# Row maxima of attention scores: one VectorE reduction with three results in place of two with one

## The edit

The two reductions of the second bank become one over 384 elements seen as three blocks of 128 keys, with three results a head: one for queries 0 to 127 and two partial ones for queries 128 to 255. `nmax` has a fourth row for the extra result, and its rows change places: row 0 is now queries 256 to 370. Before a half is split, one operation takes the minimum (the values are negated) of rows 2 and 3 for its 8 heads, and VectorE waits for its end on a new semaphore. The transposition takes the rows in the new order.

```diff
--- before.py
+++ after.py
@@ -166,7 +166,8 @@
         rstd = sb("rstd", [128, NT])
         resid = sb("resid", [128, B * NT, D])
         V = [sb(f"V{p}", [128, NT, H, VW]) for p in range(2)]
-        nmax = sb("nmax", [128, NT, H])
+
+        nmax = sb("nmax", [128, NT + 1, H])
         nm_res = sb("nm_res", [128, NT, HH])
         nm_parts = sb("nm_parts", [128, NT, PARTS, HH], BF16)
         nmT = sb("nmT", [PARTS * HH, TP], BF16)
@@ -281,7 +282,7 @@
         stack_in = [sem(f"stack_in{i}") for i in range(2)]
         v_mm_ready = sem("v_mm_ready")
         mxa_ready, mxb_ready, mxa_done, mxb_done = sem("mxa_ready"), sem("mxb_ready"), sem("mxa_done"), sem("mxb_done")
-        nm_chain, nmt_ready, = sem("nm_chain"), sem("nmt_ready")
+        nm_chain, nmt_ready, nm_joined = sem("nm_chain"), sem("nmt_ready"), sem("nm_joined")
         nmax_in = [sem(f"nmax_in{i}") for i in range(2)]
         ex_ready, exp_done, masked = sem("ex_ready"), sem("exp_done"), sem("masked")
         pv_ready, raw_ready, rawt_ready, rden_ready = sem("pv_ready"), sem("raw_ready"), sem("rawt_ready"), sem("rden_ready")
@@ -663,7 +664,7 @@
                     pe.wait_ge(nm_chain, 8 * m + 4 * half + 4)
                     for t in range(NT):
                         mm = pe.transpose(w.bitcast(BF16)[0:PARTS * HH, 128 * t:128 * (t + 1)],
-                                          nm_parts[:, t, :, :].rearrange("p a h -> p (a h)"), ident_bf[:])
+                                          nm_parts[:, (t + 1) % NT, :, :].rearrange("p a h -> p (a h)"), ident_bf[:])
                     mm.then_inc(nmt_ready, 1)
 
                 def transpose_o(c):
@@ -1155,10 +1156,10 @@
 
                 def maxima(m, h):
                     dve.wait_ge(mxa_ready, H * m + h + 1)
-                    nc.vector.tensor_reduce(nmax[:, 2, h:h + 1], mx[:, 0, 0:T], AX.X, ALU.max, negate=True).then_inc(mxa_done, 1)
+                    nc.vector.tensor_reduce(nmax[:, 0, h:h + 1], mx[:, 0, 0:T], AX.X, ALU.max, negate=True).then_inc(mxa_done, 1)
                     dve.wait_ge(mxb_ready, H * m + h + 1)
-                    nc.vector.tensor_reduce(nmax[:, 0, h:h + 1], mx[:, 1, 0:128], AX.X, ALU.max, negate=True)
-                    nc.vector.tensor_reduce(nmax[:, 1, h:h + 1], mx[:, 1, 128:384], AX.X, ALU.max, negate=True).then_inc(mxb_done, 1)
+                    nc.vector.tensor_reduce(nmax[:, 1:NT + 1, h], mx[:, 1, 0:384].rearrange("p (a c) -> p a c", a=3), AX.X, ALU.max,
+                                            negate=True).then_inc(mxb_done, 1)
 
                 def conv_evac(t):
                     n = NT * f + t
@@ -1196,10 +1197,13 @@
                 def split_maxima(m, half):
 
                     n = 8 * m + 4 * half
-                    src = nmax[:, :, half * HH:(half + 1) * HH]
+                    heads = slice(half * HH, (half + 1) * HH)
+                    src = nmax[:, 0:NT, heads]
                     dve.wait_ge(mxa_done, H * m + (half + 1) * HH)
                     dve.wait_ge(mxb_done, H * m + (half + 1) * HH)
+                    nc.vector.tensor_tensor(nmax[:, 2, heads], nmax[:, 2, heads], nmax[:, 3, heads], ALU.min).then_inc(nm_joined, 1)
                     wait(dve, nmt_ready, 2 * m + half)
+                    dve.wait_ge(nm_joined, 2 * m + half + 1)
                     nc.vector.tensor_copy(nm_parts[:, :, 0, :], src).then_inc(nm_chain, 1)
                     dve.wait_ge(nm_chain, n + 1)
                     nc.vector.tensor_tensor(nm_res[:], src, nm_parts[:, :, 0, :], ALU.subtract).then_inc(nm_chain, 1)
```

## The computation

```python
scores = jnp.einsum('bhki,bhqi->bhkq', k, q) / math.sqrt(HS)
mask = jnp.arange(n)[:, None] <= jnp.arange(n)[None, :]
scores = jnp.where(mask, scores, jnp.float32(NEG_INF))
prob = jax.nn.softmax(scores, axis=2)
combined = jnp.einsum('bhkq,bhkl->bhql', prob, v)
```

## Where the time went without the edit

| | |
|---|---|
| time of the profiled execution | 724.96 us |
| its span | 723.2 us |
| TensorE (PE) matmuls busy | 601.4 us (83%) |
| VectorE (DVE) busy | 512.8 us (71%) |
| GpSimd (POOL) busy | 413.2 us (57%) |
| ScalarE (ACT) busy | 275.4 us (38%) |
| chain that ended last, by engine | PE 48%, DVE 15%, POOL 13%, issue 6%, ACT 3% |

### Profiler output for the unedited kernel

The page is one execution under the profiler, slowest core; times in us unless marked ns, Lnnn a source line. Parts: engine busy times, 40 slices in busy tenths (PEclk is TensorE's granted clock), DMA queues, the critical chain, the costliest instruction groups (busy, mean ns, idle before and its releaser), DMA issues.

```text
span 723.2 us, 14242 instructions
## 1 busy us (share of the span) xinstructions
PE 601.4 (83%) x4020; PEld 434.0 (60%) x4020; DVE 512.8 (71%) x1844; ACT 275.4 (38%) x601; POOL 413.2 (57%) x643
## 2 busy tenths in 40 slices
PE   5857998998988889889988699988999999999000
PEld 4633655755656557557555466767788888888000
DVE  4356775785866857867867546587877888888495
ACT  1301354454453443544554345434344444443000
POOL 5320354544966948838758256545676666655375
PEclk9877999999999999999999889999999999999555
DMA  5263606628157165283389233435695555552695
GB/s 164 66 143 79 131 13 140 182 62 184 59 118 162 57 151 123 63 175 91 92 185 341 65 106 81 123 92 161 191 281 161 176 159 149 157 158 72 255 412 198
DMA packets 65500, 104.50 MB, mean 144 GB/s; under 512 B 13544, under 2 KB 52407, under 8 KB 65041
## 3 DMA queue, kind: packets, MB, share of 16 engines
q1 hardware_dynamic: 48673, 73.96, 38.8%
q0 software_dynamic: 11840, 24.98, 10.2%
q10 hardware_dynamic: 4912, 4.65, 2.1%
HBM read 60.21 MB, written 44.95 MB: 145 GB/s over the span
## 4 chain that ended last, share of the span: by engine, by line
PE 48%; DVE 15%; POOL 13%; issue 6%; ACT 3%; DMA 1%; SPq 0%; POOLq 0%; DVEq 0%
PE ex L831 13%; PE pv L845 7%; PE work L817 4%; PE pv L614 4%; POOL expert_rows L1511 4%; POOL total L1609 3%; PE mx L831 3%; PE work L650 3%; DVE nmax L1158 2%; PE mx L839 2%; POOL P L1522 2%; POOL rstd L1544 2%; PE work L630 1%; PE ex L600 1%; DVE nmax L1161 1%
## 5 line engine op out<-in xcount | busy, mean ns | idle before, releaser
L1595 POOL DMA_INDIRECT results<-scaled,place_i x108 | 105.4, 976 | 65.9 <-issue 50.6
L900 ACT ACTIVATE P<-ex 128x742 f32<-128x742 f32 x128 | 100.8, 787 | 45.0 <-PE ex L602 43.3
L1511 POOL DMA_INDIRECT expert_rows<-n,row_i x96 | 101.8, 1061 | 20.5 <-issue 19.9
L831 PE MATMUL ex<-w,rowsT 128*128 (+1 forms) x432 | 111.6, 381 | 1.0 <-ACT rowsT L1022 0.7
L1522 POOL TENSOR_SCALAR_AFFINE_SELECT P<-P 128x256 f32<-128x256 f32 x128 | 52.4, 409 | 65.2 <-ACT P L900 64.2
L1158 DVE TENSOR_REDUCE nmax<-mx 128x1 f32<-128x371 f32 x128 | 68.9, 538 | 21.2 <-PE mx L585 20.8
L845 PE MATMUL pv<-w,hiddenT 128*128 (+1 forms) x264 | 79.1, 382 | 0.2 <-DVE scaled L1404 0.2
L831 PEld LDWEIGHTS ex<-w,rowsT 128*128 128x128 f32 x432 | 73.7, 190 | 7.5 <-issue 1.7
L1022 ACT ACTIVATE rowsT<-work 128x256 f32<-128x256 f32 x132 | 50.6, 383 | 62.0 <-PE work L817 60.4
L1365 DVE COPY hiddenT<-mx 128x128 f32<-128x128 f32 x132 | 38.4, 291 | 45.1 <-PE mx L839 44.7
L1544 POOL TENSOR_TENSOR rstd<-mv,neg_half 128x1 f32<-128x1 f32 (+1 forms) x48 | 27.9, 581 | 60.2 <-DVE mv L1232 58.4
(11 more groups left out here) (207 smaller groups left out, 1312.6 us busy)
## 6 DMA issues: line engine op xcount, KB each, us to landing
rows<-expert_rows SPq DMA_DIRECT2D x108, 134.5 KB
yc<-results SPq DMA_DIRECT2D x24, 512.0 KB, 10.8
qk_scratch<-qkp SPq DMA_DIRECT2D x16, 576.0 KB, 4.1
Qs<-qk_scratch SPq DMA_DIRECT2D x96, 96.0 KB, 3.2
w<-w_in SPq DMA_DIRECT2D x3, 2176.0 KB
Ks<-qk_scratch SPq DMA_DIRECT2D x16, 288.0 KB, 4.8
Ks<-qk_scratch SPq DMA_DIRECT2D x16, 192.0 KB, 5.2
expert_rows<-n SPq DMA_DIRECT2D x24, 128.0 KB
```

The costliest lines, as they stand in the source:

```text
L831: mm = pe.matmul(hid_place(j), rowsT[:, j % 2, 128 * c:128 * (c + 1)], w13[:, c, bass.ds(expert[n], 1), :].rearrange("p a h -> p (a h)") i ...
L900: nc.scalar.activation(P[:, h % 8, :, :], ex[:, :, 0:T], ACT.Exp).then_inc(exp_done, 1)
L1511: nc.gpsimd.indirect_dma_start(out=expert_rows, out_offset=bass.IndirectOffsetOnAxis(ap=row_i[0:ROWS[t], n:n + 1], axis=0), in_=n2[0:ROWS[ ...
L1595: nc.gpsimd.indirect_dma_start(out=results, out_offset=bass.IndirectOffsetOnAxis(ap=place_i[:, u:u + 1], axis=0), in_=scaled[:, u, :], in_ ...
```

## Forecast, written ahead of the run

The prediction took no single engine to bound the attention steps, the chain passing between GpSimd, TensorE and VectorE. With 2.2 to 3.2 us removed and 1.6 added, it forecast 723.2 us, range 720.5 to 726.0.

## Timing with the edit

New time over old: 1.0051, so slower.

The changed kernel takes 726.19 us, the median of 14 runs (724.75 to 730.06), against 723.2 us before (14 runs, 720.88 to 724.37; the 3 runs that were known ahead had 724.25). The medians lie 3.0 us apart; the ratio, which is taken over all runs and not from the medians, is 1.0051, with a 95% interval of 1.0035 to 1.0066: about 3.7 us slower, where about 1 us faster was forecast.

The account below looks back on a forecast made before the run.

Parts of the forecast that it names:

- the price of the join: Ahead of the split: about 0.20 us per link on the chain, 8 at step heads, about 1.6 us added.
- The cost of a reduction: VectorE's maxima: 384 elements take about 552 ns, advancing the chain about 0.47 instead of 0.54 us, saving 0.07 a head.
- How often the saving counts: Attention steps: the cheaper reduction counts only for heads with maxima on the chain, some 31 of 128, 2.2 us removed.
- those of the first steps: Heads of the first attention steps, which the chain does not reach: may add up to 1 us of saving.
- The way to slower that was named: Attention steps: saving mostly lost behind GpSimd or TensorE, all 16 joins paid, 3.2 us more, 727.5 us; chance of slower 0.17.

## Review

### Why the prediction was wrong

**Main cause.** The change made the kernel 0.51% slower (ratio 1.0051, 1.0035 to 1.0066) because of the join. The join is the operation of 0.17 us that takes the minimum of the two partial results, with a wait for its end, ahead of the split of each half of the heads. In the second half's case it stands at the start of a step (one sequence's turn in the pipeline, about 50 us), where TensorE is already waiting for VectorE. In the full steps it lengthens that wait from 0.54 to 0.82 us, and in 5 of the 7 steps of the profiled execution TensorE then had a low stretch: 1.2 GHz in place of 2.4 GHz for 3.4 us. With it the scores and the convolution take 4.78 us where they took 3.11, and the step as a whole takes 51.0 us where a step of the same kernel without a low stretch takes 49.3 and one of the kernel before 49.75. Put alone on the old kernel, the join raised 723.8 to 733.57 us; with the join left out, the merged reduction took 719.34 us; and with the join kept and ten matmuls that nobody reads added to that wait in each step, no low stretch came at the starts of steps and the kernel took 721.65 us.

**The step that failed** is the price of the join: "A link of this kind costs about 0.20 us on the chain", times 8: 1.6 us. The latency was about right: it measured 0.21 to 0.26 us a step, by the steps with the join and no low stretch against those without a join. What was left out is the clock, as the sum took all of TensorE's durations as fixed. They are not: in the three full steps with a low stretch, the join cost about 0.24 us by its latency and about 1.67 us by the clock (51.01 less 49.34). In all, the joins cost about 7.6 us in place of 1.6, by the ratios to the kernel before with them and without (1.0051 less 0.9946, of 723.8 us).

**The cost of a reduction** was forecast by a slope from two shapes: 384 elements with three results 552 ns, 0.47 us on the chain. It took 549 ns and 0.48 us. Three results cost nothing that can be seen. The Trainium skill, page "VectorE: DVE Perf Modes", section on the perf-mode tier table, has `tensor_reduce` at its single rate whatever the type and memory. The rows agree as far as they go, which is f32 from PSUM: time rises with the elements, 414 ns for 256, 538 for 371, 549 for 384. Merging saves the part of an instruction that does not depend on them: the 128-element reduction took 281 ns, so 281 and 414 became 549.

**How often the saving counts** was put too low: 31 of 128 heads on the chain, 2.2 us, at most 3.2 with those of the first steps. Without the join the merged reduction made full steps 0.64 us shorter, as much as 9 of 16 heads would give at 0.07 us each, where 31 of 128 are about 4 of 16; and the kernel became 3.9 us shorter (0.9946 of 723.8 us; by the interval 2.5 to 5.4). Which heads gave the rest was not tried. The share of a line on one chain counts only the places where this line was the last to end, so heads beside it may have given something too.

**The way to slower that was named**, all 16 joins paid and the saving lost behind GpSimd and TensorE, 727.5 us, came close in time by luck and was wrong in kind. The saving was not lost (719.34 us without the join), and the joins in mid step cost little: with the 8 joins of the second halves moved ahead of the step's end and the other 8 left in place, the kernel took 720.09 us.

**The granted clock** could have been asked about. It stands in each answer on a stretch of time, and before the change it read 1.00 from 71 to 395 us. That looked like a constant; it was read with waits of 0.39 and 0.54 us at the starts of steps, and said nothing of longer ones. The Trainium skill, page "TensorE: Matmul & The Clock Gate", Part 1, describes a monitor of TensorE's activity that switches between 1.2 and 2.4 GHz. The traces agree: both levels are seen, the lower one follows the longer wait (in 5 of 7 steps), and with ten matmuls put into the same wait the higher one stayed at the starts of all steps.

### What to carry to other kernels

When a change adds latency to a place where TensorE waits, price also the case that TensorE's next stretch runs at 1.2 GHz (here 1.67 us for 0.28 us of wait), and read the granted clock at that very place in short stretches, not as a mean over the run. If a small dependent operation has to be added, put it where its operands are ready and nobody waits: the same join moved ahead into the step before turned a loss of 0.5% into a gain of 0.45%. Where the wait can't be removed, matmuls that nobody reads can hold the clock: here ten of them in each step did, and the next useful matmul came 1.04 us behind the last one with them and without.

### What the runs showed of the hardware that was not expected

- A single wait of 0.82 us with a shorter one of 0.39 us ahead of it was in most steps followed by half the clock for 3.4 us; with 0.54 us in place of 0.82 it never was, in the 15 such steps of three traces: before, without the join, and with the join moved ahead.
- The longer wait doesn't lower the clock every time. The changed kernel waited 0.81 us in the step at 172 us and kept 2.4 GHz; the old kernel with the join waited 0.82 us at 331 us and kept it too, and in the changed kernel's step at 76 us a wait of 0.92 us, without the one of 0.39 us ahead of it, left it at 2.4 GHz. What decides between such steps was not tried.
- The slowed steps of the changed kernel came in a row: low stretches from 223.9, 275.1, 326.3 and 377.5 us, 51.2 us apart, with steps of 51.0 us. That a slowed step hands its timing on to the next is a guess that no run here tests.
- A reduction with three results, written to strided columns, took no longer than the slope for one result gave (549 ns against 552).
